# Attention by batch: fp32 row-tiled scores, adaptive gain and shift ahead of the transpose, and bo moved into the second part

## What was changed

The unit of the pipeline becomes one batch. Scores are made from q and k in fp32 as projected, one head in each 32-row tile of TensorE, so the splits of q and k, the repacking and the block-diagonal tiles fall away; the columns of Wq and Wk are permuted in setup so that head 4*i+a lies in row tile i. All 16 heads' scores of a batch are made in one run of matmuls into four banks, which the transposes of the probabilities of the batch before then reuse. Gain and shift are applied by GpSimd ahead of the transpose of x, from rows broadcast through DRAM; ScalarE copies the high part and VectorE subtracts for the low part straight from PSUM. The bias bo is added by GpSimd in the feed-forward block. Two halves (b = 0 and 1) of a step do the k and the q projection of the next pair in turn.

```diff
--- before.py
+++ after.py
...
+    def load_gains(self, sp, ada_rows, q, b):
+        at_least(sp, self.res_ready, (q - 1) * 2 + (b + 1))
+        sp.dma_start(self.adab[:, b, :], ada_rows[bass.ds(q * 2 + b, 1), :].to_broadcast([P, 2 * self.DM])).then_inc(self.adab_in[b], DMA)
...
+    def residual(self, pool, q, slot, b):
+        out = self.xres[:, slot, b, :]
+        at_least(pool, self.xn_ready, q * 2 + (b + 1))
+        at_least(pool, self.adab_in[b], (q + 1) * DMA)
+        pool.tensor_tensor(out, self.xn[:, b, :], self.adab[:, b, 0:self.DM], ALU.mult).then_inc(self.res_half, 1)
+        at_least(pool, self.res_half, q * 2 + (b + 1))
+        pool.tensor_tensor(out, out, self.adab[:, b, self.DM:], ALU.add).then_inc(self.res_ready, 1)
+    def transpose(self, pe, q, slot, b):
+        at_least(pe, self.res_ready, q * 2 + (b + 1))
+        at_least(pe, self.x_split, q * 2 + b)
         for c in range(self.CH):
-            last = pe.transpose(self.psX[:, c, :], self.xn[:, b, c * P:(c + 1) * P], self.ident[:, :])
+            last = pe.transpose(self.psX[:, c, :], self.xres[:, slot, b, c * P:(c + 1) * P], self.ident[:, :])
         last.then_inc(self.xt_done, 1)
...
-    def copy(self, act, q, b):
+    def high(self, act, q, u, b):
         at_least(act, self.xt_done, q * 2 + (b + 1))
-        at_least(act, self.x_split, q * 2 + b)
-        at = bass.ds(q * 2 + b, 1)
-        for c in range(self.CH):
-            last = act.activation(self.xTf[:, c, :], self.psX[:, c, :], ACT.Identity,
-                                  scale=self.adaT[:, c, at], bias=self.adaT[:, self.CH + c, at])
-        last.then_inc(self.xt_copied, 1)
-    def split(self, dve, q, b):
-        at_least(dve, self.xt_copied, q * 2 + (b + 1))
-        at_least(dve, self.q_done, q * 4)
+        act.activation(self.xT[u][0][:, :, b * P:(b + 1) * P], self.psX[:, :, :], ACT.Copy).then_inc(self.x_hi, 1)
+    def low(self, dve, q, u, b):
         at = slice(b * P, (b + 1) * P)
-        split(dve, self.xT[0][:, :, at], self.xT[1][:, :, at], self.xTf[:, :, :], self.x_hi, self.x_split, q * 2 + b)
+        at_least(dve, self.x_hi, q * 2 + (b + 1))
+        dve.tensor_tensor(self.xT[u][1][:, :, at], self.psX[:, :, :], self.xT[u][0][:, :, at].bitcast(F32),
+                          ALU.subtract).then_inc(self.x_split, 1)
...
+    def add_bo(self, pool, n, u, b):
+        at_least(pool, self.r_in[u], ((n - u) // 2 + 1) * DMA)
+        pool.tensor_tensor(self.r[u][:, b, :], self.r[u][:, b, :], self.bo_bc[:, :], ALU.add).then_inc(self.bo_added, 1)
...
+        def in_slots(t, c):
+            return t[:, c, :].rearrange("p (a i d) -> p a i d", i=4, a=4)
         def low(eng, i, chunks):
             eng.wait_ge(w_hi, i + 1)
-            eng.tensor_tensor(split_w[i][1][:, chunks, :], raw[i][:, chunks, :],
-                              split_w[i][0][:, chunks, :].bitcast(F32), ALU.subtract)
+            for c in chunks:
+                if names[i] == "v":
+                    eng.tensor_tensor(split_w[i][1][:, c, :], raw[i][:, c, :], split_w[i][0][:, c, :].bitcast(F32), ALU.subtract)
+                else:
+                    eng.tensor_tensor(in_slots(split_w[i][1], c), by_slot(raw[i], c),
...
-                pool.memset(t[:, :, :, :, :].bitcast(F32), 0.0).then_inc(zeroed, 1)
-            pool.wait_ge(zeroed, len(kbd))
-            low(pool, 2, slice(CH // 2, CH))
+            low(pool, 2, range(CH // 2, CH))
...
-                    step(i * 2 + (first + u), u, Stages(True, True, True, True, True, False, False))
+            first, last = 4, PAIRS - 5
+            for p in range(-2, first):
+                for b in range(2):
+                    step(p, p % UNROLL, b, half(p, b, PAIRS))
+            with eng.Fori(0, (last - first + 1) // UNROLL) as i:
...
-            def spread_k(q, b):
-                at_least(sp, k_split, q * G + G)
-                at_least(sp, qk_done, (q - 1) * SLOTS + (G * b + G))
-                for j in range(HG):
-                    rows = slice(HD * j, HD * j + HD)
-                    sp.dma_start(kbd[b][rows, :, :, j, :].bitcast(F32), kT[rows, :, :, b * P:(b + 1) * P].bitcast(F32)).then_inc(kbd_in[b], DMA)
-                    low = (HD * j + P // 2) % P
-                    sp.dma_start(kbd[b][low:low + HD, 0, :, j, :].bitcast(F32), kT[rows, 0, :, b * P:(b + 1) * P].bitcast(F32)).then_inc(kbd_in[b], DMA)
...
+            def step(p, u, b, on):
+                t = p * 2 + b
+                if on.done:
+                    store(t - 2, b)
+                if on.bias:
+                    load_bias(t + 2, p + 1, b)
+                if on.load:
+                    norm.load(sp, p + 4, u % 2)
+                if on.gains:
+                    norm.load_gains(sp, ada_rows, p + 3, b)
+                if on.tail and b == 0:
                     load_first_group()
-                if on.norm:
-                    norm.load(sp, p + 2)
-                if on.proj:
...
+            def normalize_p(t, b, g):
+                heads = slice(HG * g, HG * g + HG)
+                at_least(pool, rinv_ready, t * G + (g + 1))
+                pool.tensor_tensor(s[:, b, heads, :], s[:, b, heads, :],
+                                   rinv[:, b, heads].unsqueeze(2).to_broadcast([P, HG, S]), ALU.mult).then_inc(prob_ready, 1)
+            def step(p, u, b, on):
+                t = p * 2 + b
+                if on.turn:
+                    norm.residual(pool, p + 2, (u + 2) % UNROLL, b)
+                if on.prev:
+                    normalize_p(t - 1, 1 - b, G - 1)
+                if on.mask:
+                    for g in range(G - 1):
+                        add_mask(p + b, 1 - b, g)
+                if on.attn:
+                    normalize_p(t, b, 0)
+                if on.mask:
+                    add_mask(p + b, 1 - b, G - 1)
+                if on.attn:
+                    normalize_p(t, b, 1)
+                if on.stats:
+                    norm.root(pool, p + 3)
+                if on.attn:
+                    normalize_p(t, b, 2)
+                if on.tail and b == 0:
+                    pool.wait_ge(second.bo_in, DMA)
+                    for m in range(second.NB):
+                        second.add_bo(pool, 0, 0, m)
+                    second.root(pool, 0)
...
-            def copy_q(q, g):
-                at_least(act, q_done, q * G + (g + 1))
-                at_least(act, q_split, q * G + (g - 1))
-                at_least(act, qk_done, (q - 1) * SLOTS + (G + g + 1))
-                bank = psD[(g + 1) % 2 if g < 2 else 1]
-                act.activation(qf[:, g % 2, :], bank[:, 0:2 * P], ACT.Identity, bias=bq_s[:, g:g + 1], scale=HD ** -0.5)
-                for i, half in enumerate(HALVES):
-                    last = act.activation(qT[half, g, i, :], bank[half, 0:2 * P], ACT.Identity,
-                                          bias=bq_s[half, g:g + 1], scale=HD ** -0.5)
-                last.then_inc(q_copied, 1)
...
+            def copy_q(q, u, a):
+                at_least(act, q_done, q * G + (a + 1))
+                act.activation(qf[:, u, a, :], psD[1 - a % 2][:, 0:2 * P], ACT.Identity, bias=bq_s[:, a:a + 1],
+                               scale=HD ** -0.5).then_inc(q_copied, 1)
...
+            def step(p, u, b, on):
+                t, copy = p * 2 + b, copy_q if b else copy_k
+                kq = (p + 1, (u + 1) % 2)
+                if on.prev:
+                    exps(t - 1, 1 - b, G - 1)
+                if on.proj:
+                    copy(*kq, 0)
+                if on.prev:
+                    copy_pT(t - 1, 0)
+                    copy_pT(t - 1, 1)
+                if on.attn:
+                    exps(t, b, 0)
+                if on.proj:
+                    copy(*kq, 1)
+                if on.prev:
+                    copy_pT(t - 1, 2)
+                    copy_pT(t - 1, 3)
+                if on.proj:
+                    copy(*kq, 2)
+                if on.attn:
+                    exps(t, b, 1)
+                if on.proj:
+                    copy(*kq, 3)
+                if on.turn:
+                    norm.high(act, p + 2, u % 2, b)
+                if on.attn:
+                    exps(t, b, 2)
+                if on.split_o:
+                    act.wait_ge(wo_in, DMA)
...
-            def split_q(q, g):
-                at_least(dve, q_copied, q * G + (g + 1))
-                for i, half in enumerate(HALVES):
-                    last = dve.tensor_tensor(qT[HALVES[1 - i], g, i, :], qf[half, g % 2, :],
-                                             qT[half, g, i, :].bitcast(F32), ALU.subtract)
-                last.then_inc(q_split, 1)
...
-            def scores(p, t, b, g):
+            def add_bv(m, u, b):
+                at_least(dve, v_done, m + 1)
+                at_least(dve, pv_done, m - 3)
+                dve.tensor_tensor(v[:, u, b, :], psD[1][:, :], bv_bc[:, :], ALU.add).then_inc(v_ready, 1)
+            def scores(t, p, b, g):
```

(179 more changed lines are left out.)

464 lines of the change are left out of this document (123 added, 341 removed).

## What the kernel has to compute

```python
emb = silu(_sin_emb(timestep)) @ W_ada + b_ada
scale, shift = jnp.split(emb[:, None, :], 2, axis=-1)
x = _ln(src) * (1.0 + scale) + shift
q, k, v = (heads(x @ W + b) for W, b in ((Wq, bq), (Wk, bk), (Wv, bv)))
scores = einsum('bhqd,bhkd->bhqk', q / sqrt(32), k) + attention_bias
scores = where(src_mask, -inf, scores)
ctx = einsum('bhqk,bhkd->bhqd', softmax(scores), v)
x = x + (ctx @ Wo + bo)
h = _ln(x) * g2 + beta2
return x + _gelu2(h @ W1 + b1) @ W2 + b2
```

## Baseline

| what | value |
|---|---|
| median of three runs | 2750.17 us (2747.64 to 2753.22) |
| span of the profiled execution | 2749.9 us |
| TensorE busy / its weight loads | 2608.5 us (95%) / 2152.0 us (78%) |
| VectorE busy | 1646.0 us (60%) |
| ScalarE busy | 1152.7 us (42%) |
| GpSimd busy | 889.7 us (32%) |
| 1300 to 2700 us: TensorE, VectorE busy | 1397.86 us, 455.78 us of 1400 |
| 260 to 660 us: TensorE, VectorE busy | 373.46 us, 377.19 us of 400 |

### One profiled run, no edit

One profiled execution on the slowest core, in us unless ns is written; L12 is line 12 of the kernel. 1 busy time (PEld: TensorE's weight loads), 2 busy tenths in 40 slices (PEclk: granted clock), 3 DMA queues, 4 the chain that ended last, 5 costly groups with the idle time before them and its releaser, 6 DMA issues.

```text
span 2749.9 us, 47237 instructions
## 1 busy us (share of the span) xinstructions
PE 2608.5 (95%) x15386; PEld 2152.0 (78%) x15386; DVE 1646.0 (60%) x3087; ACT 1152.7 (42%) x3625; POOL 889.7 (32%) x767
## 2 busy tenths in 40 slices
PE   5899999999999999987999999999999999999999
PEld 3778777877777878776888888788887887878887
DVE  6899999999999999995423332332233323322322
ACT  3667777767776767774321122112211221112111
POOL 3666666666666666662000000000000000000000
PEclk8999999999999999998999999999999999999999
DMA  6556555556555556553200000000000000000000
GB/s 183 144 155 167 155 144 149 160 155 167 153 146 149 158 156 166 153 151 96 73 20 31 32 14 18 32 31 14 18 31 32 13 19 32 31 10 22 31 16 16
DMA packets 307526, 236.72 MB, mean 86 GB/s; under 512 B 27808, under 2 KB 265504, under 8 KB 303328
## 3 DMA queue, kind: packets, MB, share of 16 engines
q1 hardware_dynamic: 307424, 235.22, 30.5%
HBM read 151.01 MB, written 33.82 MB: 67 GB/s over the span
## 4 chain that ended last, share of the span: by engine, by line
PE 52%; DVE 1%; issue 0%; ACT 0%; DVEq 0%
PE psH L1088 9%; PE psH L1090 9%; PE psH L1089 9%; PE psY L1088 8%; PE psY L1090 8%; PE psY L1089 8%; PE turn L201 1%; DVE hT_hi L219 0%; DVE hT_lo L222 0%; ACT gf L1021 0%; DVE wo_hi L1046 0%; DVE r L1063 0%; DVE w_lo L1053 0%; ACT w_hi L1026 0%; DVEq L953 0%
## 5 line engine op out<-in xcount | busy, mean ns | idle before, releaser
L1021 ACT ACTIVATE gf<-psH,b_c 128x512 f32<-128x512 f32 x256 | 176.2, 688 | 1184.2 <-PE psH L1090 1184.2
L1046 DVE CAST wo_hi<-gf 128x512 fp32r<-128x512 f32 x256 | 109.6, 428 | 925.4 <-ACT gf L1021 925.4
L650 ACT ACTIVATE s<-s,nmx 128x128 f32<-128x128 f32 x1024 | 398.6, 393 | 162.3 <-DVE nmx L715 161.3
L1088 PE MATMUL psH<-hT_hi,w_hi 128*128 128x512 f32 x1024 | 405.9, 396 | 7.3 <-DVE w_lo L1053 5.1
L1088 PE MATMUL psY<-w_hi,wo_hi 128*128 128x512 f32 x1024 | 410.4, 401 | 0.0
L1090 PE MATMUL psH<-hT_hi,w_lo 128*128 128x512 f32 x1024 | 406.0, 396 | 0.0
L1089 PE MATMUL psH<-hT_lo,w_hi 128*128 128x512 f32 x1024 | 405.4, 396 | 0.0
L1090 PE MATMUL psY<-w_hi,wo_hi 128*128 128x512 f32 x1024 | 405.0, 396 | 0.0
L1089 PE MATMUL psY<-w_lo,wo_hi 128*128 128x512 f32 x1024 | 404.4, 395 | 0.0
L586 POOL TENSOR_TENSOR s<-s,rinv 128x512 f32<-128x512 f32 x256 | 266.4, 1040 | 422.8 <-DVE rinv L721 422.8
L580 POOL TENSOR_TENSOR bias<-bias,mneg 128x512 f32<-128x512 f32 x256 | 329.8, 1288 | 2.1 <-DVE mneg L726 2.1
(11 more groups left out here) (152 smaller groups left out, 5356.5 us busy)
## 6 DMA issues: line engine op xcount, KB each, us to landing
bias<-in_bias SPq DMA_DIRECT2D x128, 512.0 KB, 4.9
adab<-ada_rows SPq DMA_DIRECT2D x32, 1024.0 KB, 6.1
kbd<-kT SPq DMA_DIRECT2D x256, 128.0 KB, 2.6
xin<-in_x SPq DMA_DIRECT2D x32, 512.0 KB, 3.8
kbd<-kT SPq DMA_DIRECT2D x256, 64.0 KB, 2.3
resid<-rout SPq DMA_DIRECT2D x64, 256.0 KB, 3.0
r<-resid SPq DMA_DIRECT2D x16, 1024.0 KB, 5.6
out<-r SPq DMA_DIRECT2D x64, 256.0 KB, 2.2
```

Of the source, the lines that this page charges most:

```text
L650: last = act.activation(s[:, g % 2, j, :], s[:, g % 2, j, :], ACT.Exp, bias=nmx[:, g % 2, j:j + 1], accum_out=sums[:, g % 2, j:j + 1])
L1021: act.activation(gf[:, j % 2, :], psH[j % 2][:, :], ACT.Gelu_apprx_sigmoid, bias=b1_c[:, j:j + 1]).then_inc(gelu_done, 1)
L1046: dve.tensor_copy(gT[0][:, j % 2, :], gf[:, j % 2, :]).then_inc(g_hi, 1)
L1088: pe.matmul(out_ap, sh, mh, start=start, stop=False)
```

## A guess before measuring

VectorE and TensorE share the attention block's limit; afterwards TensorE's 32.8 us plus 2 us handovers make 34.8 us a pair, 2.8 less, 90 us over 32 pairs, against 10 us of costs: 2670 us, range 2605 to 2750.

## On the chip

Run time went down by 5.6%.

The changed kernel takes 2596.31 us (median of four runs, 2594.74 to 2597.41) against 2749.6 us for the kernel before (four runs beside it), a ratio of 0.944 with a 95% interval of 0.9426 to 0.9453: 153 us faster, where 80 us were forecast, and below the range of 2605 to 2750 us.

What follows compares the result with a forecast made beforehand.

Steps and rivals of the forecast that it cites:

- VectorE is the tighter engine: Attention block: VectorE, busy 35.49 of 37.6 us a pair, is tighter than TensorE (35.08), and its lateness opens TensorE's gaps.
- VectorE needs about 22 us a pair: Attention block: without the splits of q and k (11.5 us a pair) and the cast of x, VectorE needs about 22 us.
- a row-tiled score costs what a tiled value product costs: Scores on TensorE: priced like the tiled fp32 value product, 2.3 us for 32 heads in place of 4.6 us a pair.
- the rival to the other side: Scores on TensorE: row tiles don't overlap, 9.1 us a pair, kernel near 2830 us; chance of a slower kernel 0.13.
- TensorE falls to about 32.8 us busy a pair: Attention block: with cheaper scores, TensorE's busy time falls from 35.08 to about 32.8 us a pair.
- the bank handovers of the batchwise order: Attention block: scores evicted before transposes reuse their bank, dense copies queued behind ScalarE's exponentials; 2 us a pair of waits.
- 10 us go against it: Outside the steady pairs: gains through DRAM before the first transpose, deeper pipeline fill and drain, bo before second norm; 10 us.

## Review

### Why the prediction was wrong in size and right in direction

The main cause of the 153 us: the change takes 10.4 us of work a pair off VectorE (35.5 to 25.1 us busy), which had held the pace, and 2.7 us a pair of score matmuls off TensorE, which then holds it. A pair went from 37.4 to 32.8 us, 150 us over 32 pairs. Neither part does it alone. (TensorE's times below are summed from start to start over pairs 6 to 26.) In the kernel before, with half of the score matmuls left out and VectorE's work kept, the time was 2759.5 us, no gain at all. With the splits of q and k cut to two columns but all scores kept, 2672.4 us, half of the gain, with TensorE busy 98% of the time. With the splits gone and half of the score matmuls, still in the old slot order, 2630.0 us. With the splits' instructions put back on VectorE in the changed kernel, 2770.7 us. With every score made twice in the changed kernel, 1.8 us of TensorE time more a pair, 2640.0 us, and 1.5 of the 1.8 us showed in the time of a pair.

- That VectorE is the tighter engine and that its lateness opens TensorE's gaps: right. With only the splits cut down in the kernel before, TensorE's idle time went from 2.54 to 0.55 us a pair and the kernel took 77 us less.
- That VectorE needs about 22 us a pair once the splits and the cast of x are gone: too low, it was 25.1. The normalization of x took 1618 ns in place of 542, twice a pair, and two instructions of the statistics, once a pair each, took 1.2 and 1.0 us in place of 0.16. These instructions now wait for GpSimd (last section). It cannot have cost much in time: TensorE was idle only 0.6 us a pair.
- That a row-tiled score costs what a tiled value product costs, 71 ns a head, 2.3 us a pair: right. It measured 69 ns, 2.2 us a pair (4.84 before; 4.6 were read from one group). The work of different row tiles overlaps: a score matmul of 128 columns adds 35 ns, a transpose of x, 128 columns of fp32 on the whole array, 103 ns. The Trainium skill, page "TensorEngine Tiling (Array Packing)", Key Properties, says that different tiles can load weights and multiply in parallel; this trace agrees.
- That the scores' row tiles don't overlap and cost 9.1 us a pair, near 2830 us in all: the rival to the other side, rejected by the same 2.2 us. Its time was also added up too low: 39.6 us a pair is 2.0 x 32 = 64 us over the kernel before, so 2830 us leaves almost nothing for the 2 us of waits a pair that the forecast itself has.
- That TensorE falls to about 32.8 us busy a pair: it fell to 32.2 us. The scores saved 2.6 us, not 2.3. Transposes of the probabilities, value products and transposes of x took 3.66 + 2.33 + 1.06 = 7.05 us a pair before and 3.49 + 2.02 + 0.82 = 6.33 us after, 0.72 us less for the same matmuls; the first come in four runs a pair in place of eight, the second in two in place of four, the third in two as before. But the projections of q, k, v and the output took 23.0 us before and 23.6 us after, so that nearly all of this went again; why they took longer was not tried. In the kernel with every score made twice, the first 32 matmuls of a run cost 0.23 us more than the second 32. The Trainium skill, page "TensorEngine Tiling (Array Packing)", Key Properties, says that a change of tiling mode drains TensorE; the 0.23 us are in keeping with that, though no run here separates a drain from other costs of starting a run.
- That the bank handovers of the batchwise order cost 2 us a pair: this is the step that failed. The changed kernel's TensorE was idle 0.61 us a pair (0.53 us in the pair from 605.72 to 638.48 us). No row stood behind the 2 us; they lie close to the old kernel's own idle time, 2.5 us, which the prediction had just blamed on VectorE, and once that blame is right, most of them has to go with it. Even the old slot order, with the splits gone and half of the score matmuls, left TensorE idle only 0.71 us a pair. The term missed by 1.4 us, 45 us over 32 pairs.
- That 10 us go against it for the gains' way through DRAM, filling, draining and bo: the start is 7.1 us later (first projection at 46.1 us, 39.0 before), and the first transpose of x does wait, by way of GpSimd, for gains from DRAM. But it is made up elsewhere: outside the 150 us of the pairs the kernel gained another 3.5 us, in the attention block and the feed-forward block. The term missed by some 14 us.

Sum of what was missed: the pair was to gain 2.8 us and gained 4.68, 1.88 x 32 = 60 us, and some 14 us lie outside the pairs; together they are the difference between 2670 and 2596 us. Roughly three quarters of the pair's error are the waits (1.4 us), most of the rest is the scores (0.3 us).

What the batchwise order is worth by itself stays bounded and not settled. The old order without the splits and with half of the score matmuls ran at 33.22 us a pair, the changed kernel at 32.76, 0.46 us less, and its scores alone take 0.59 us a pair less (2.21 against 2.80). So no gain of the order as such shows in the time of a pair; the row-tiled scores in the old order were not tried. Of the 34 us between these two kernels 15 are the pairs, 9 are the rest of the attention block, and 9 are the feed-forward block, where every kernel with half of the score matmuls took 7 to 8 us more than the kernel before, for a reason that was not looked for.

### What to carry to other kernels

When two engines are both busy over 90% of a stretch, price a change that relieves both by the work that is left on each, and give up the old waits with the engine that caused them: a wait term for the new kernel needs its own row, not the old idle time carried over. Relieving the second engine alone can gain exactly nothing (here 14.5 us less TensorE work in 400 us, no change in a pair's time), so a change like this must be judged as a whole. The small matmuls, regrouped, took 0.7 us of TensorE time a pair less at the same arithmetic, but the projections took 0.6 us more: only the sum over a whole pair says what an order is worth.

### What the runs showed of the hardware

Some VectorE instructions wait for GpSimd, and the profile counts the wait as their own busy time. In the kernel before, VectorE's subtraction for k took between 0.42 and 1.48 us for the same 128x256 elements. From 300 to 1000 us 57 of them started while GpSimd was idle and took 0.43 us on average, 19 started in the middle of a GpSimd instruction and took 1.38 us. In the kernel with splits of two columns (duration in ns, least/middle/most):

```profile
L70 DVE TENSOR_TENSOR kT<-kf,kT x80: 160/680/1259, 327.6 to 998.5; 128x2 fp32r<-128x2 f32 x80
```

Here 40 started while GpSimd was idle and took 0.16 us on average. The other 40 started while GpSimd worked, took 1.23 us, and each ended 16 to 20 ns after an instruction of GpSimd had ended; the longest is close to one addition of GpSimd, 1.29 us. In the changed kernel the same befalls the normalization of x and two instructions of the statistics with two columns each:

```profile
L119 DVE TENSOR_SCALAR xn<-xin,mean,rstd 128x512 f32<-128x512 f32 x43 | 69.6, 1618 | 0.0
...
L57 DVE TENSOR_TENSOR part<-part 128x2 f32<-128x2 f32 x22 | 26.8, 1220 | 0.8
L55 DVE TENSOR_TENSOR part<-st 128x2 f32<-128x2 f32 x22 | 21.7, 988 | 0.0
```

Before the change the normalization took 542 ns on average and the other two 161 and 155 ns. From 300 to 1000 us all of them (36, 18 and 18) started while GpSimd was idle before, and all (43, 22 and 22) start in the middle of a GpSimd instruction after. VectorE's timeline, then GpSimd's, of the changed kernel:

```profile
611.89 1.62 DVE L119 TENSOR_SCALAR xn<-xin,mean,rstd 128x512 f32<-128x512 f32 x1
613.43 0.16 DVE L681 RECIPROCAL rinv<-sums 128x4 f32<-128x4 f32 x1
```

```profile
610.70 3.96 POOL L553 TENSOR_TENSOR bias<-bias,mneg 128x512 f32<-128x512 f32 x3
614.62 1.03 POOL L560 TENSOR_TENSOR s<-s,rinv 128x512 f32<-128x512 f32 x1
```

Instructions with one operand in PSUM (0.66 to 0.69 us for 512 columns) or that reduce one SBUF operand kept their time in all runs: of the reductions of the scores in the changed kernel 127 started while GpSimd worked and 42 while it was idle, and both took 0.67 us. The Trainium skill, page "SBUF — State Buffer", SBUF: two separate sides, calls the pair of ports that VectorE and GpSimd share "an **exclusive lock**, not a bandwidth split", held for a whole instruction by whichever starts first of a GpSimd instruction and a VectorE instruction in a 2-port mode or with two SBUF inputs; the trace agrees. So part of what the change took off VectorE was waiting and not arithmetic: splits of q and k were instructions of this kind, and the new low part of x, read from PSUM, is not. But the waiting partly moves on to the next such instruction. Cutting the splits to two columns shortened only those that did not meet GpSimd, and freed 3.4 us a pair; taking them away freed 10.9 of their 11.5 us.
